# Half batches of a routed block: the gate product on GpSimd, and another order of the last three halves

## The diff under test

The product of the modulated half with the row `gb` is issued by POOL for halves 0 to 5, in two pieces, and remains on DVE for halves 6 and 7. Steps of the routed halves are moved; half 5 begins 8 steps earlier; half 6 is divided and partly projected in the last group. The reciprocals of the first 12 heads are taken for halves 6 and 7 together in a tile of their own (`sums_end`), and those of the last group of heads come from its output directly, for both halves. Expert weights 2 and 3 are split into high and low parts by DVE alone. The order on SP and of the written-out end changes with these.

```diff
 def first_step(h):
-    return STEPS * (2 * h + 3) + 14
+    return STEPS * (GROUPS - 1) + 3 if h == INSIDE else STEPS * (2 * h + 3) + 14 - 8 * (h == INSIDE - 1)
-def halves_at(i, c, last=INSIDE):
+def halves_at(i, c, last=INSIDE + 1):
...
-OP_AT, XT_AT, SC_AT, RK_AT = (16, 18), (32, 34), 38, 42
-AFTER = [("op", 6, 0), ("op", 6, 1), ("op", 7, 0), ("op", 7, 1), ("xt", 6, 0), ("xt", 6, 1), ("sc", 6), ("rk", 6),
+OP_AT, XT_AT, SC_AT, RK_AT = (17, 20), (36, 38), 41, 47
+AFTER = [("op", 7, 0), ("xt", 6, 0), ("xt", 6, 1), ("op", 7, 1), ("sc", 6), ("rk", 6),
...
# SP
+            def last_recips():
+                heads, cols = H - HPG, H * BLK // P
+                parts = heads * BLK // cols
+                for u in range(2):
+                    sp.wait_ge(o_stored[u], FREE + 16 * OUTS * (GROUPS - 1))
+                    sp.dma_start(sums_end[0:parts, u], dram["sums"][B - 1, u, 0:heads].rearrange("h (a s) -> (h a) s", s=cols)).then_inc(rt["sums_in"], 16)
+                sp.wait_ge(rt["recip_ready"], INSIDE + 1)
...
+                sp.wait_ge(rt["chosen_ready"], INSIDE)
+                sp.wait_ge(rt["ms_ready"], 2 * INSIDE)
+                for u in range(2):
+                    load_rc(INSIDE + u, heads)
+            def load_last_rows(h, recips):
+                sp.wait_ge(rt["last_recip_ready"], h - INSIDE + 1)
+                for head in range(HPG):
+                    at = (HPG + head) * DH
+                    sp.dma_start(rc(h)[at:at + DH, 1, :], recips[2 * DH * head + DH:2 * DH * (head + 1), :]).then_inc(
+                        last_rc_in[h - INSIDE], 16)
...
             def body(b, g, nxt):
...
                 if i == GROUPS - 1:
...
+                    last_recips()
                     load_x(INSIDE + 1)
+                if h == INSIDE - 1:
+                    begin_half(h)
+                    return_recips(h)
                 store_out(g, b, 0)
+                if i == GROUPS - 1:
+                    load_last_rows(INSIDE, wo[:].rearrange("p c d -> p (c d)"))
+                    change_x(INSIDE)
+                    load_up(6)
...
# ACT
-                m = (STEPS * i + c - STEPS * (GROUPS - 2) - 14) // 2
-                if c % 2 == 0 and 0 <= m < 2 * KC:
-                    up_high(m)
-                m = (STEPS * i + c - STEPS * (GROUPS - 1) - 5) // 2
-                if c % 2 and 0 <= m < 2 * KC:
-                    if m == 0:
-                        act.wait_ge(pv_done[1], FREE + NU // 2 * (GROUPS - 1))
-                    up_high(2 * KC + m)
+                if i == GROUPS - 2 and c % 4 == 1 and c < 16:
+                    up_high(c // 4)
...
# POOL
+            def take_product(h, part):
+                pl.wait_ge(rt["h2_ready"], 2 * h + part + 1)
+                if part == 0 and h:
+                    pl.wait_ge(rt["base_stored"], 16 * h)
+                hold(pl, rt["held"])
+                half = slice(2 * part, 2 * part + 2)
+                nc.gpsimd.tensor_tensor(base(h)[:, half], z(h)[:, half], rows3[:, GB - SB].unsqueeze(1).broadcast_to([P, 2, D]),
+                                        ALU.mult).then_inc(rt["product_ready"], 1)
...
-                    if 66 <= rel < 66 + 2 * NB:
-                        scatter(h, rel - 66)
+                    start = 49 if h == INSIDE - 1 else 66
+                    if start <= rel < start + 2 * NB:
+                        scatter(h, rel - start)
...
+                    if rel == 43 or rel == 44:
+                        take_product(h, rel - 43)
...
             a, b = INSIDE, INSIDE + 1
-            for m in range(5):
-                scatter(a - 1, m)
             take_rstd(a)
-            for m in range(5, 2 * NB):
-                scatter(a - 1, m)
...
# DVE
+            def recips_of_group(qb, out):
+                dve.wait_ge(o_used, FREE + 2 * (GROUPS - 1) + qb + 1)
+                if qb:
+                    dve.wait_ge(o_stored[0], FREE + 16 * OUTS * GROUPS)
+                else:
+                    dve.wait_ge(rt["wog_ready"], B)
+                nc.vector.reciprocal(out, out_sb[qb][:]).then_inc(rt["last_recip_ready"], 1)
...
-                    if rel == 41 or rel == 44:
-                        take_product(h, rel // 44)
...
-                    if rel == 46 or rel == 47:
-                        add_base(h, rel - 46)
...
+                    if rel == 52 or rel == 53:
+                        add_base(h, rel - 52)
...
+                if i == GROUPS - 1 and c == 6:
+                    take_last_recips()
+                if i == GROUPS - 1 and c == 12:
+                    recips_of_group(0, wo[:].rearrange("p c d -> p (c d)"))
...
+                if i == GROUPS - 1 and (7 <= c < 11 or 13 <= c < 17):
+                    m = c - 7 if c < 11 else c - 9
+                    if m == 0:
+                        dve.wait_ge(pv_done[1], FREE + NU // 2 * (GROUPS - 1))
+                        dve.wait_ge(rt["w_in"], 16 * E // 2)
+                    up_both(m)
...
             a, b = INSIDE, INSIDE + 1
-            for kc in range(KC):
-                divide(a, kc)
             divide(b, 0)
-            dve.wait_ge(o_used, FREE + 2 * GROUPS)
-            dve.wait_ge(o_stored[0], FREE + 16 * OUTS * GROUPS)
-            nc.vector.reciprocal(out_sb[0][:], out_sb[1][:]).then_inc(rt["last_recip_ready"], 1)
-            for part in range(2):
-                add_x(a, part)
-            for part in range(2):
-                take_stats(a, part)
+            add_x(a, 1)
+            take_stats(a, 1)
             aggregate(a)
+            recips_of_group(1, out_sb[0][:])
```

More of the change, by code:

```diff
@@ L125, in route_entries @@
         order += [("sc", h)] if rel == SC_AT else []
-        order += [("rk", h)] if rel == RK_AT else []
+        order += [("rk", h)] if rel == RK_AT - 2 * (h == INSIDE - 1) else []
     return order
@@ L302, in front @@
         max_mid = [pool.sb(f"max_mid{w}", [HPG * KT, P], BF16) for w in range(2)]
+        with ExitStack() as soon:
+            sums_end = Pool(nc, soon, "end").sb("sums", [P, 2, H * BLK // P], F32)
         masked = [pool.sb(f"masked{v}", [P, BLK], BF16) for v in range(3)]
@@ L376, in front @@
                  "base_ready", "base_stored", "pool_step", "dve_step", "wr_ready", "token_ready", "tile_ready", "power_ready", "filled",
-                 "fill_stored", "w_in", "wd_in", "wh_ready", "wl_ready", "held")
+                 "fill_stored", "wh_own", "w_in", "wd_in", "wh_ready", "wl_ready", "held")
         rt = {n: pool.sem(f"r_{n}") for n in names}
-        scattered, w_late = pool.sems("scattered"), pool.sems("w_late", E // 2)
+        scattered, w_late, last_rc_in = pool.sems("scattered"), pool.sems("w_late", E // 2), pool.sems("last_rc_in")
         block = ctx.enter_context(nc.Block())
@@ L436, in store_out, with load_rc @@
                     sp.dma_start(dram["sums"][b, qb, g * HPG:(g + 1) * HPG], out_sb[qb][DH::2 * DH, :]).then_inc(o_stored[qb], 16)
-            def load_sums(h, n, heads):
+            def load_rc(h, heads):
                 b, u = divmod(h, 2)
[L441 to L450, removed]
                 for kc in range(KC):
@@ L454, in return_recips @@
                         [some, DH, BLK])).then_inc(rt["rc_in"], 16)
+            def return_recips(h):
+                b, u = divmod(h, 2)
+                sp.wait_ge(rt["recip_ready"], h + 1)
+                sp.dma_start(dram["recips"][b, u].rearrange("h (a s) -> (h a) s", s=sums.shape[1]), sums[:]).then_inc(rt["recip_stored"], 16)
+                sp.wait_ge(rt["recip_stored"], 16 * (h + 1))
+                if h:
+                    sp.wait_ge(rt["chosen_ready"], h)
+                load_rc(h, H)
+            def last_recips():
[6 more added lines that the diff above has]
+                for u in range(2):
+                    sp.dma_start(dram["recips"][B - 1, u, 0:heads].rearrange("h (a s) -> (h a) s", s=cols), sums_end[0:parts, u]).then_inc(
+                        rt["recip_stored"], 16)
+                sp.wait_ge(rt["recip_stored"], 16 * (INSIDE + 2))
+                sp.wait_ge(rt["chosen_ready"], INSIDE)
+                sp.wait_ge(rt["ms_ready"], 2 * INSIDE)
+                for u in range(2):
+                    load_rc(INSIDE + u, heads)
[5 more added lines that the diff above has]
+                        last_rc_in[h - INSIDE], 16)
             def load_rows(b):
@@ L478, in begin_half, with change_x @@
                 b, u = divmod(h, 2)
+                sp.wait_ge(o_stored[u], FREE + 16 * OUTS * G * (b + 1))
+                sp.dma_start(sums[:], dram["sums"][b, u].rearrange("h (a s) -> (h a) s", s=sums.shape[1])).then_inc(rt["sums_in"], 16)
+                if h:
+                    sp.wait_ge(rt["ms_ready"], 2 * h)
+                sp.dma_start(ot_in[:], dram["o"][b, :, :, u * BLK:(u + 1) * BLK].rearrange("(c h) d s -> (h d) c s", c=KC)).then_inc(rt["ot_in"], 16)
+            def change_x(h):
+                b, u = divmod(h, 2)
                 if h:
@@ L521, in _ @@
```

(141 more changed lines are left out.)

17 lines of the change are left out of this document (3 added, 14 removed).

## What the kernel has to compute

```python
x = L0_attn_x                                    # (4, 1024, 256) float32
mod = (_silu(L0_c) @ L0_wmod).reshape(4, 6, 1, -1)
sa, ca, ga, sb, cb, gb = (mod[:, m] for m in range(6))
ga, gb = (sign * max(abs(.), 0.25) of each)
h = _layernorm(x) * (1 + ca) + sa
x = x + ga * attention(h)                        # 16 heads of 16, causal, 1024 tokens; out @ wo.T
h = _layernorm(x) * (1 + cb) + sb
x = x + gb * ffn(h)

def ffn(h):                                      # 8 experts, the best 2 for each token
    xn = rms_norm(h, norm_scale)
    top, idx = top_k(xn @ w_router.T, 2)
    weights = softmax(top)
    for each token and each of its 2 experts e:
        u, gate = split(xn @ w_up[e].T)          # 256 -> 2 x 512
        down = (u * silu(gate)) @ w_down[e].T    # 512 -> 256
    return sum(down * weights) + h
```

## Baseline

| what | value |
|---|---|
| median of 3 runs | 1168.12 us (1163.41 to 1169.02) |
| profiled execution, its own time | 1165.66 us |
| span of the profiled execution | 1163.7 us |
| busy: PE, DVE, ACT, POOL | 990.4, 780.8, 570.9, 434.7 us |
| last attention product of PE (line 697) starts | 718.40 us |
| first load of the experts' block (line 1596) | 789.07 us |

### Its profile

How to read it: one execution, slowest core, us unless ns; L and a number is a source line. 1 busy time by engine, 2 the same in 40 slices (tenths; PEclk the granted TensorE clock), 3 DMA queues, 4 the chain that set the end, 5 groups by cost and what they waited for, 6 DMA issues and landing times. The chain is left out here.

```text
span 1163.7 us, 20490 instructions
## 1 busy us (share of the span) xinstructions
PE 990.4 (85%) x5994; PEld 571.0 (49%) x5995; DVE 780.8 (67%) x2460; ACT 570.9 (49%) x938; POOL 434.7 (37%) x568
## 2 busy tenths in 40 slices
PE   4898919998999989899889886515999999999995
PEld 2454403332333323333233321414888888888884
DVE  3657608887888888988988754775555555555552
ACT  1554406666666756657667486534333333333331
POOL 1333202222222425234252343261555555555553
PEclk9999959999999999999999987656999999999998
DMA  4486290446435475452755215641444444444443
GB/s 153 140 226 145 91 145 6 70 66 116 84 52 123 74 140 115 65 127 63 145 102 215 80 30 169 237 145 30 80 81 81 81 81 81 79 80 81 78 81 50
DMA packets 85692, 118.96 MB, mean 102 GB/s; under 512 B 16017, under 2 KB 60566, under 8 KB 83958
## 3 DMA queue, kind: packets, MB, share of 16 engines
q1 hardware_dynamic: 68918, 91.03, 33.6%
q0 software_dynamic: 16704, 27.08, 13.0%
HBM read 77.02 MB, written 39.53 MB: 100 GB/s over the span
## 5 line engine op out<-in xcount | busy, mean ns | idle before, releaser
L799 ACT ACTIVATE att_prob<-att_ps 128x384 f32<-128x384 f32 (+2 forms) x384 | 303.1, 813 | 202.0 <-PE att_ps L720 199.5
L600 PE MATMUL att_ps<-att_ks,att_qs 96*128 96x512 bf16 (+3 forms) x768 | 248.3, 336 | 62.8 <-DVE rte_wr L1449 26.4
L720 PE MATMUL att_ps<-att_qs,att_ks 98*128 98x512 bf16 (+3 forms) x768 | 240.7, 335 | 8.7 <-ACT att_prob L799 6.8
L1115 DVE CUSTOM_DVE_ANT_0 att_masked<-att_ps,mask 128x128 bf16<-128x128 f32 (+3 forms) x512 | 236.0, 482 | 16.2 <-PE att_ps L600 15.5
L993 POOL TENSOR_SCALAR_AFFINE_SELECT att_prob<-att_prob 128x256 f32<-128x256 f32 x256 | 108.3, 424 | 367.8 <-ACT att_prob L799 366.8
L600 PEld LDWEIGHTS att_ps<-att_ks,att_qs 96*128 96x128 bf16 x768 | 75.4, 98 | 279.0 <-issue 94.5
L1117 DVE TENSOR_REDUCE att_negmax<-att_ps 128x1 f32<-128x512 f32 x256 | 175.6, 686 | 30.9 <-PE att_ps L600 28.9
L697 PE MATMUL att_ps<-att_prob,att_vs 128*32 128x512 f32 (+3 forms) x1536 | 170.1, 516 | 1.1 <-POOL att_prob L993 0.6
L1727 POOL DMA_INDIRECT exp_gb<-batch_gates,exp_batch x71 | 70.0, 985 | 159.1 <-DVE exp_y L1744 86.0
L1718 POOL DMA_INDIRECT out<-exp_y,exp_token x71 | 112.6, 1586 | 35.1 <-issue 26.3
L1638 PE MATMUL exp_ps<-wuh,exp_xth 128*128 x284 | 119.4, 420 | 1.1 <-DVE exp_xtl L1749 1.1
(11 more groups left out here) (193 smaller groups left out, 1507.1 us busy)
## 6 DMA issues: line engine op xcount, KB each, us to landing
att_qs<-q_parts SPq DMA_DIRECT2D x96, 128.0 KB, 4.6
att_ks<-k_parts SPq DMA_DIRECT2D x96, 128.0 KB, 6.8
exp_x<-x_by_expert SPq DMA_DIRECT2D x71, 129.0 KB, 2.1
wu<-in_wu SPq DMA_DIRECT2D x8, 1024.0 KB, 8.4
q_parts<-prj_parts SPq DMA_DIRECT2D x16, 384.0 KB, 2.5
k_parts<-prj_parts SPq DMA_DIRECT2D x16, 384.0 KB, 2.6
prj_x<-in_x SPq DMA_DIRECT2D x8, 512.0 KB, 5.1
rte_x<-in_x SPq DMA_DIRECT2D x8, 512.0 KB, 5.9
```

The lines of the kernel that those rows point to most:

```text
L600: return nc.tensor.matmul(ps[:, bank, 0:n], qs[g][0:PRODUCTS * DH, head, qt * P:(qt + 1) * P], ks[g][0:PRODUCTS * DH, head, k0:k0 + n], st ...
L720: ins = nc.tensor.matmul(ps[:, bank, at:at + width], ks[g][0:ROWS, head, kt * P:(kt + 1) * P], qs[g][0:ROWS, head, q0:q0 + width], start=T ...
L799: nc.scalar.activation(prob[s % 2][:, head, 0:n], ps[:, ST + 2 * (c % 2):ST + 2 * (c % 2) + 2, :].rearrange("p a n -> p (a n)")[:, 0:n], A ...
L1115: return nc.vector.tensor_tensor_reduce(masked[v][:, 0:n], ps[:, bank, 0:n], keep["mask"][:, BLK - n:], -1.0, -MASKED, ALU.add, ALU.min, out)
```

## On the chip

Run time went up by 1.4%.

The changed kernel took 1184.12 us (median of 4 runs, 1180.99 to 1187.03), the kernel before 1168.13 us (4 runs beside them). The ratio is 1.0145, with a 95% interval of 1.0107 to 1.0183: slower by 16 us, where 12 us less had been forecast. The profiled execution has a span of 1181.7 us, 18.0 more than before.

What follows compares the result with a forecast made beforehand. It took PE as the fullest engine in the attention, DVE close behind, and ACT in the last group. Gains of 3 + 3 + 6 = 12 us off 1168 gave 1156 us, 8 times in 10 between 1147 and 1166.

Steps and rivals of the forecast that it cites:

- The attention becomes 3 us shorter: In the attention: DVE loses 8.2 us of products to POOL; less than half counts as PE is fuller, 3 us off.
- The product on POOL costs no wait: In the attention: twelve products go to POOL, about 15 us in all, in steps where it masks nothing; no new wait.
- The last group becomes 3 us shorter: Last head group: ACT, the fullest engine, gives DVE four halvings of 1.07 us each; 3 of 4.3 us are won.
- The prediction's way to the other side: Added DVE work and SyncE's waits hold half 6 in PE's queue, POOL's products delay masking: 1176 us; slower had chance 0.05.
- Behind the attention 6 us are won: After the attention: half 7 comes 4.5 us nearer, 1.5 us more as half 6 no longer shares its engines; 6 us.
- Half 6 was to be half projected inside the attention: Before the attention ends: half 6 is divided and half projected, so it no longer shares half 7's engines, 1.5 us.

## Afterwards

### Why the prediction was wrong

**The main cause of the slower kernel is that DVE takes the routed halves' entries out of the ring one step after PE puts them in.** These entries are the product with wo, the router scores and the ranks. With their takes put back into their step for halves 0 to 5, and nothing else, the changed kernel took 1156.9 us instead of 1184.1: 27 us less, and 1.2% faster than the kernel before (ratio 0.9877, 0.9837 to 0.9916). The late take alone, added to the kernel before, made it 17 us slower (1185.9 against 1168.4). The ring has three banks. An entry of a routed half that stays one step longer leaves two for the row maxima, and PE and DVE then wait for each other. In the attention PE's matmuls waited 10.9 us for DVE's sum of the product and x (12 times), 7.3 us for the scores and 3.9 us for the ranks; in the kernel before, and with the takes put back, they waited for none of the three.

Point by point:

- *The attention becomes 3 us shorter, since DVE is relieved, "the later places of the router steps in the ring included".* This is the step that failed: the later places are priced within a gain, with no term for the bank that a later take holds. It counted busy times and not the order in which banks come free. The attention became 54.7 us longer, while DVE's share in one window of it fell from 87 to 79 of 100 us. In the profiled executions the late take is 27.9 of it: 11.0 us of PE's idle time and 16.9 of the same matmuls at a lower clock.
- *The product on POOL costs no wait.* Nothing speaks against it: 1257 ns on POOL for the 1262 forecast, and with the product put back on DVE the kernel took 1186.8 us against 1184.1, a difference that the runs don't resolve. The 8.2 us that DVE lost bought nothing that could be measured in this kernel, where PE and DVE wait for each other; without the late takes it was not tried.
- *The last group becomes 3 us shorter.* It became 6.5 us longer (36.4 against 29.9). ACT was taken for the fullest engine, with 34.0 of 40 us, but PE had 33.9 of the same 40. ACT was relieved, from 26.3 us busy in the group to 21.0; the products of half 6, whose reciprocals come from the same group, make PE wait 6.0 us in its order. The prediction's way to the other side named this wait in PE's queue, with a delay of POOL's masks, and put a net 8 us of loss on the two; it was a side cause.
- *Group 13 of the 16 groups of heads was not looked at.* It grew from 38.0 to 53.8 us. Half 5 was moved 8 steps earlier, and the load of its sums came to stand behind 5 MB of expert weights. With that load alone put ahead of the weights the kernel took 1177.4 us, 6.7 less.
- *Behind the attention 6 us are won.* The direction was right and the size near: the stretch to the experts fell by 8.3 us (69.8 to 61.5), and half 7's products with wo came 7.6 us nearer, not 4.5, to the last output. Half 6 was to be half projected inside the attention; both parts were, 5.7 us of PE.
- *The start was left out of the sum.* Two small loads, of the router weights and the norm scale, moved ahead of the projections and gave 27 us: with them alone moved, the kernel before took 1143.9 us against 1170.5. The move is in the change, though not in the lines of the diff shown above, and the profile's list of the costliest groups showed 26.4 us of PE's idle time put down to the router weights. Against that kernel the changed one is 40 us slower (1184.1 against 1143.9).

The sum after the fact, from the traces: -27.3 (start) + 54.7 (attention) - 8.3 (end) - 1.1 (experts) = +18.0 us of span. Of the 54.7, the odd ones of the 16 groups of heads from 5 to 11 hold 25.1, group 13 15.8, group 14 9.5 and group 15, the last, 6.5, and the other groups give back 3.4 (the groups are cut at the exponentials, so they add to some 53). Some 6 of the 54.7 may come with the early start, since the attention of the kernel before took 536.1 us and not 529.7 with the two loads moved.

What stays open: with the takes in step the changed kernel still takes 13 us more than the kernel before with the early loads (1156.9 against 1143.9). Group 13 (50.9 against 36.7 us), group 15 (36.4 against 29.7) and the odd groups 5 to 11 (154.6 against 145.3) hold it, less what the even groups and the end win. No run has both the takes in step and the load of half 5's sums ahead of the weights, and the wait for half 6 in the last group was read from the trace alone.

### What to carry to other kernels

In a ring of few buffers, the step in which a consumer takes an entry counts as much as the step in which the producer makes it: moving the take back by one step to spare the consumer a wait takes a buffer from everybody else. Before a term of a sum is taken from busy times, look for the buffer that both engines share, and count how many entries are in flight. And read every moved transfer in a diff for what it now stands behind or ahead of: here one such move won 27 us and another lost 7, where the product moved from DVE to POOL made no difference that could be measured.

### What the runs showed of the hardware

A wait of PE can cost more than its length, as the granted clock can fall with it. With the takes in step PE was idle 11.0 us less in the attention and busy 16.9 us less for the same matmuls, at a mean granted clock of 0.95 instead of 0.92. At one place in the work, the router scores of half 0, the clock fell in both kernels: with a wait of 1.66 us there it stayed at the lower level for 13.7 us, without it for 3.4 us.

The two don't go in proportion. With the sums of half 5 loaded ahead of the weights, PE was idle 6.3 us less in the attention than in the changed kernel, and yet busy 3.0 us more (515.1 against 512.1), at a clock of 0.91 instead of 0.92. With the two small loads moved in the kernel before, it was idle 1.0 us more and busy 5.5 us more (488.8 against 483.3), at 0.96 instead of 0.97. So some 5 us of PE's busy time in one profiled execution can come from where the clock falls, and a part of the 16.9 us may be of that kind. The 27 us of time rest on all the runs, not on this split.

The Trainium skill, "TensorE: Matmul & The Clock Gate", section "Part 1: The HAM clock gate", says that the throttled level is the default and that activity of the engine releases it. The traces agree in part: the attention with the late takes was granted less (0.92) than the one without (0.95), but the kernel with the sums first waited less and was granted no more. Where in the attention the clock fell differed between kernels that are alike there: the odd groups 5 to 11 took 163.7 us in one and 169.1 us in another, while the five even ones from 4 to 12 took 177.3 us in both.
